# Unrolled attention steps, zero stores moved to SyncE and to the expert stage, and first-chunk expert results gathered

**Trace summary.** The page is one execution under the profiler, slowest core; times in us unless marked ns, Lnnn a source line. Parts: engine busy times, 40 slices in busy tenths (PEclk is TensorE's granted clock), DMA queues, the critical chain, the costliest instruction groups (busy, mean ns, idle before and its releaser), DMA issues. The chain is left out here.

```text
span 2745.7 us, 50221 instructions
## 1 busy us (share of the span) xinstructions
PE 2257.6 (82%) x14901; PEld 1094.9 (40%) x14901; DVE 1978.8 (72%) x3585; ACT 1731.0 (63%) x3956; POOL 1428.6 (52%) x1577
## 2 busy tenths in 40 slices
PE   2799999899996867897915999999999968589895
PEld 1222222222221337897911222222222213489895
DVE  7778778777875766665676788888888856566476
ACT  1477777777774734564612788888878857256564
POOL 3577777777774567777732221212212201577775
PEclk9799999999998978998955999999999989799997
DMA  5443343334437132233334354343443471333326
GB/s 148 114 113 100 81 130 101 93 89 131 102 83 217 45 92 77 78 84 101 97 86 127 83 140 104 95 130 98 117 118 89 133 192 27 121 77 82 106 79 197
DMA packets 326653, 293.54 MB, mean 107 GB/s; under 512 B 43872, under 2 KB 309432, under 8 KB 326488
## 3 DMA queue, kind: packets, MB, share of 16 engines
q1 hardware_dynamic: 289784, 231.07, 32.9%
q0 software_dynamic: 17728, 36.47, 3.9%
q10 hardware_dynamic: 18992, 24.16, 3.1%
HBM read 153.50 MB, written 136.18 MB: 106 GB/s over the span
## 5 line engine op out<-in xcount | busy, mean ns | idle before, releaser
L934 DVE TENSOR_REDUCE aa_row_max<-aa_a_ps 128x2 f32<-128x1024 f32 x512 | 602.0, 1219 | 208.2 <-PE aa_a_ps L597 200.6
L934 DVE TENSOR_REDUCE ab_row_max<-ab_a_ps 128x2 f32<-128x1024 f32 x512 | 601.7, 1219 | 180.2 <-PE ab_a_ps L597 174.7
L724 ACT ACTIVATE wide_space<-aa_b_ps 128x512 f32<-128x512 f32 x1024 | 575.2, 599 | 241.7 <-PE aa_b_ps L615 214.5
L724 ACT ACTIVATE wide_space<-ab_b_ps 128x512 f32<-128x512 f32 x1024 | 575.1, 599 | 187.5 <-PE ab_b_ps L615 161.2
L1747 ACT ACTIVATE f_hiddenT<-f_up_ps,wide_space 128x128 f32<-128x128 f32 x1192 | 339.9, 368 | 254.1 <-PE f_down_ps L1714 241.7
L825 POOL TENSOR_TENSOR wide_space<-wide_space,aa_band 128x576 f32<-128x576 f32 x256 | 359.7, 1405 | 215.4 <-ACT wide_space L724 215.2
L615 PE MATMUL aa_b_ps<-aa_q_stack,aa_k_stack 99*128 99x512 bf16 x1024 | 371.3, 397 | 77.8 <-ACT wide_space L724 53.0
L615 PE MATMUL ab_b_ps<-ab_q_stack,ab_k_stack 99*128 99x512 bf16 x1024 | 367.3, 393 | 71.8 <-ACT wide_space L724 50.4
L1664 POOL DMA_INDIRECT results_dram<-f_ys,f_return_to x298 | 327.7, 1100 | 90.8 <-issue 60.7
L1704 PE MATMUL f_up_ps<-f_xsT,wide_space 128*128 128x128 f32 x2384 | 330.4, 283 | 35.1 <-DVE wide_space L1787 32.3
L1478 POOL DMA_INDIRECT sorted_dram<-rows_space,rt_slot_of x256 | 270.7, 1057 | 125.3 <-issue 76.3
(11 more groups left out here) (268 smaller groups left out, 2650.7 us busy)
## 6 DMA issues: line engine op xcount, KB each, us to landing
f_xs<-sorted_dram SPq DMA_DIRECT2D x298, 65.0 KB, 1.9
aa_q_parts_dram<-rows_space SPq DMA_DIRECT2D x48, 384.0 KB
aa_k_stack<-aa_k_parts_dram SPq DMA_DIRECT2D x96, 192.0 KB
aa_q_stack<-aa_q_parts_dram SPq DMA_DIRECT2D x96, 192.0 KB
ab_q_parts_dram<-rows_space SPq DMA_DIRECT2D x48, 384.0 KB, 6.7
ab_k_stack<-ab_k_parts_dram SPq DMA_DIRECT2D x96, 192.0 KB
ab_q_stack<-ab_q_parts_dram SPq DMA_DIRECT2D x96, 192.0 KB
rows_space<-results_dram SPq DMA_DIRECT2D x32, 512.0 KB, 6.6
```

Source lines behind the costliest of these rows:

```text
L724: nc.scalar.activation(probs[:, slot % (2 * GROUP), c, :], b_ps[:, c % 2, :], ACT.Exp).then_inc(exp_done, 1)
L934: nc.vector.reduce_max(by_head[:, GROUP * g + 2 * i:GROUP * g + 2 * i + 2, c], a_ps[:, 2 * i:2 * i + 2, :], AX.X).then_inc(max_taken, 1)
```

**Old kernel.**

| | us |
|---|---|
| median of 3 runs (lowest, highest) | 2738.49 (2737.82, 2738.90) |
| the profiled execution's own time | 2747.53 |
| its span | 2745.7 |
| PE busy | 2257.6 (82%) |
| DVE busy | 1978.8 (72%) |
| ACT busy | 1731.0 (63%) |
| POOL busy | 1428.6 (52%) |
| sorted rows scattered by POOL (L1478) | 270.7 in 256 issues |
| results sent back by POOL (L1664) | 327.7 in 298 issues |

**Computes.**

```python
x = x + attn_a(layernorm(x))   # x: 16 x 512 x 128, 16 heads of 8, relative position bias
x = x + ffn(layernorm(x))
x = x + attn_b(layernorm(x))   # 16 heads of 8, no position bias
x = x + ffn(layernorm(x))

def ffn(x):                    # 8 experts, top 2 of each row, 128 -> 512 -> 128
    probs = softmax(x @ gate_w.T)
    topk_probs, topk_idx = top_k(probs, 2)
    hidden = relu(einsum('th,ehf->tef', x, w1) + b1)
    all_out = einsum('tef,efh->teh', hidden, w2) + b2
    gathered = take_along_axis(all_out, topk_idx[:, :, None], axis=1)
    return sum(gathered * topk_probs[:, :, None], axis=1)
```

**Change tried.** All attention steps are unrolled, so their waits are constants. The zeros of the first layer are stored in 13 parts by SyncE, one each in the steps 0 to 12 of the first attention; those of the second layer go to a second `sorted_dram`, in 13 parts during the first expert stage, and the second attention stores none. More scatters of chunk 0 are issued in the attention. In the expert stage the results of the first chunk (39 tiles) are stored by SyncE in sorted order into `first_dram` and gathered by 32 indirect DMAs of GpSimd; the others go back as before. GpSimd issues 16 gathers, then all 32 scatters of chunk 2, then 16 gathers in turns with results. Routing of chunk 2 ends at step 42, not 48. Piece 2 is added within the expert loop; for pieces 3 to 7 ScalarE scales both halves and VectorE adds them.

```diff
         def steps(eng, step, after=None):
-            for s in (-2, -1, 0):
-                step(Step(s), s % 2, lambda stage, s=s: active(stage, s))
-                if after is not None:
-                    after(s)
-            with eng.Fori(0, (BATCH - 4) // unrolled) as reg:
-                for i in range(unrolled):
-                    step(Step(1 + i, unrolled, reg), (1 + i) % 2, lambda stage: True)
-            for s in range(BATCH - 3, BATCH + 1):
+            for s in range(-2, BATCH + 1):
                 step(Step(s), s % 2, lambda stage, s=s: active(stage, s))
...
+                    if load and 0 <= st.first < ZERO_STORES:
+                        sp.wait_ge(tables.marked, 4)
+                        clear_sorted(sp, router.xs_dram, tables.zeros, st.at(lambda s: s * ZERO_WORDS), zeros_stored)
...
-                    if s == BATCH - 3:
-                        router.clear_sorted(act)
...
-                        router.begin_scatter(pool, 10 if biased else 20)
+                        router.begin_scatter(pool, 15 if biased else 25)
...
+def clear_sorted(sp, sorted_dram, zeros, first, stored):
+
+    rows = sorted_dram.rearrange("(p s) e -> p (s e)", p=P)
+    part = rows[:, first:first + ZERO_WORDS] if isinstance(first, int) else rows[:, bass.ds(first, ZERO_WORDS)]
+    runs = part.rearrange("p (n e) -> p n e", e=ZERO_RUN)
+    run = zeros[:].rearrange("p (o e) -> p o e", o=1)
+    sp.dma_start(runs, run.broadcast_to([P, ZERO_WORDS // ZERO_RUN, ZERO_RUN])).then_inc(stored, 16)
...
-        ROUTE_STEPS = {18: 0, 21: 1, 24: 2, 29: 3, 36: 4, 44: 5, 48: 6}
-        FIND_STEP, EXP_STEP, COUNT_STEP = 53, 19, 33
-        FETCH_STEPS = {88: 0, 90: 1}
-        COMBINE_STEP = 96
-        BACK_FIRST = 24
-        LAST_PIECES = CHUNK_START[2] // PIECE
+        ROUTE_STEPS = {18: 0, 20: 1, 23: 2, 27: 3, 33: 4, 39: 5, 42: 6}
+        FIND_STEP, EXP_STEP, COUNT_STEP = 47, 19, 31
+        FETCH_STEPS = {137: 2, 138: 3}
+        COMBINE_STEP = 104
+        GATHER_FIRST = 16
+        CLEAR_STEPS = {4 + 10 * i: i for i in range(ZERO_STORES)}
+        LATE_STEP, LATE_PIECE = 141, CHUNK_START[1] // PIECE
+        LAST_PIECES = LATE_PIECE + 1
...
+                def store(n):
+
+                    sp.wait_ge(ys_ready, n + 1)
+                    tiles = first_dram.rearrange("(s p) e -> s p e", p=P)
+                    sp.dma_start(tiles[n], ys[:, n % YS_RING, :]).then_inc(returned[group_of(n)], 16)
...
                 def step(s, on):
+                    if 0 <= s - 1 < SLOT_START[1]:
+                        store(s - 1)
                     if on(AHEAD) and s + AHEAD >= AHEAD - 2:
                         load(s + AHEAD)
+                    if next_sorted is not None and s in CLEAR_STEPS:
+                        clear_sorted(sp, next_sorted, tables.zeros, CLEAR_STEPS[s] * ZERO_WORDS, next_cleared)
...
-                for n in range(BACK_FIRST):
-                    give_back(n)
-                done = BACK_FIRST
-                for n in range(2 * CHUNK_TILES[2]):
-                    scatter(2, n, n + 1)
+                def gather(n):
+
+                    if n == 0:
+                        pool.wait_ge(gather_ready, 1)
+                        for g in range(GROUPS_OF[0]):
+                            pool.wait_ge(returned[g], 16 * group_sizes[g])
+                        for c in range(2):
+                            pool.wait_ge(scattered[c], 16 * 2 * CHUNK_TILES[c])
+                    t, i = n // 2, n % 2
+                    nc.gpsimd.indirect_dma_start(
+                        out=returned_rows[:, t // PIECE, t % PIECE, i * EMBD:(i + 1) * EMBD], out_offset=None,
+                        in_=first_dram, in_offset=bass.IndirectOffsetOnAxis(ap=gather_of[:, i, t:t + 1], axis=0)
+                    ).then_inc(gathered[t // PIECE], 16)
+
+                for n in range(GATHER_FIRST):
+                    gather(n)
+                scatter(2, 0, 2 * CHUNK_TILES[2])
+                done = SLOT_START[1]
+                for n in range(GATHER_FIRST, 2 * CHUNK_TILES[0]):
                     give_back(done)
+                    gather(n)
                     done += 1
                 for n in range(done, total):
                     give_back(n)
...
                 for j in range(LAST_PIECES, PIECES):
-                    act.wait_ge(pieces_loaded[j % 4], 16 * 2 * (j // 4 + 1))
-                    for t in range(PIECE):
-                        share, n = returned_rows[:, j % 4, t, EMBD:2 * EMBD], j * PIECE + t
-                        last = nc.scalar.activation(share, share, ACT.Copy, scale=gates[:, 1, n:n + 1])
-                    last.then_inc(second_scaled, 1)
+                    act.wait_ge(pieces_loaded[j % 4], loads_of(j))
+                    for i in range(2):
+                        for t in range(PIECE):
+                            share, n = returned_rows[:, j % 4, t, i * EMBD:(i + 1) * EMBD], j * PIECE + t
+                            last = nc.scalar.activation(share, share, ACT.Copy, scale=gates[:, i, n:n + 1])
+                        last.then_inc(scaled, 1)
...
                     for i in range(2):
+                        dve.wait_ge(scaled, 2 * (j - LAST_PIECES) + i + 1)
+                        last = nc.vector.tensor_tensor(x_rows, x_rows, returned_rows[:, j % 4, :, i * EMBD:(i + 1) * EMBD],
+                                                       ALU.add)
```

More of the change, by code:

```diff
@@ L65 @@
 LOADS = 4
-ZERO_ROWS = 3
-ZERO_STORES = sum(1 + (n % ZERO_ROWS > 0) for n in SLOT_TILES)
+ZERO_STORES = BATCH - 3
+ZERO_WORDS = SLOT_START[-1] * ROW_WORDS // ZERO_STORES
+ZERO_RUN = ZERO_WORDS // 5
+assert ZERO_STORES * ZERO_WORDS == SLOT_START[-1] * ROW_WORDS and 5 * ZERO_RUN == ZERO_WORDS
 ONES_WORD = float(np.array([0x3F803F80], np.uint32).view(np.float32)[0])
@@ L284, in attention_phase @@
         load = Load(nc, sems, ctx, *load_args) if load_args else None
+        zeros_stored = router.zeros_stored
         first_part = BATCH * TILES // LOADS
@@ L386, in attention_phase, with steps @@
         PAIRS = HEADS * TILES // 2
-        def steps(eng, step, unrolled=2, after=None):
-            for s in (-2, -1, 0):
-                step(Step(s), s % 2, lambda stage, s=s: active(stage, s))
-                if after is not None:
-                    after(s)
-            with eng.Fori(0, (BATCH - 4) // unrolled) as reg:
-                for i in range(unrolled):
-                    step(Step(1 + i, unrolled, reg), (1 + i) % 2, lambda stage: True)
-            for s in range(BATCH - 3, BATCH + 1):
+        def steps(eng, step, after=None):
+            for s in range(-2, BATCH + 1):
                 step(Step(s), s % 2, lambda stage, s=s: active(stage, s))
@@ L1178, in __init__ @@
         self.tile_starts = sb("tile_starts", [P, EXPERTS, max(CHUNK_TILES)])
-        self.zeros = sb("zeros", [P, ZERO_ROWS * ROW_WORDS])
+        self.zeros = sb("zeros", [P, ZERO_RUN])
         self.places_int = None
@@ L1252, in __init__ @@
         self.gates = sb("gates", [P, 2, ALL_TILES])
+def clear_sorted(sp, sorted_dram, zeros, first, stored):
[4 more added lines that the diff above has]
+    sp.dma_start(runs, run.broadcast_to([P, ZERO_WORDS // ZERO_RUN, ZERO_RUN])).then_inc(stored, 16)
 class Router:
-    def __init__(self, nc, sems, norm_space, tag, spaces, tables, space, x_sb, mv_all, rstd, ident, xs_dram,
+    def __init__(self, nc, sems, norm_space, tag, spaces, tables, space, x_sb, mv_all, rstd, ident, xs_dram, zeros_stored,
                  w1, b1, w2, b2):
@@ L1277, in __init__ @@
         self.returned_rows = spaces.rows[:, 0:ALL_TILES * EMBD].rearrange("p (n t e) -> p n t e", t=PIECE, e=2 * EMBD)
-        self.zeros_stored = sem("zeros_stored")
+        self.zeros_stored = zeros_stored
         self.x_normT = self.last_rows.rearrange("p (i q) -> p i q", q=SEQ)
@@ L1323, in temp @@
         return self.temps[:, i * size:(i + 1) * size].rearrange("p (t e) -> p t e", e=EXPERTS)
[L1325 to L1336, removed]
     def mark_rows(self, dve, lo, hi):
@@ L1468, in route @@
                 last = nc.vector.tensor_scalar(self.slot_of[:, i, span], self.slot_f[:, i, span], float(ROW_WORDS),
-                                               float(1 - i), ALU.mult, ALU.add)
+                                               float(ROW_WORDS * P * SLOT_START[c] + 1 - i), ALU.mult, ALU.add)
             last.then_inc(self.routed, 1)
@@ L1478, in scatter @@
             self.nc.gpsimd.indirect_dma_start(
-                out=self.xs_dram[c].rearrange("s (e o) -> (s e) o", o=1), in_=self.rows[:, t, part], in_offset=None,
+                out=self.xs_dram.rearrange("s (e o) -> (s e) o", o=1), in_=self.rows[:, t, part], in_offset=None,
                 out_offset=bass.IndirectOffsetOnAxis(ap=self.slot_of[:, i, t:t + 1], axis=0)).then_inc(self.scattered[c], 16)
@@ L1484, in begin_scatter, with ffn_phase @@
             pool.wait_ge(self.routed, 1)
-            pool.wait_ge(self.zeros_stored, 16 * ZERO_STORES)
```

(72 more changed lines are left out.)

**Estimate beforehand.** Four places were taken to set the end where the change acts, each priced alone: 42 + 31 + 12 - 6 + 3 = 82 us, so 2738.5 - 82 = 2656 us, range 2632 to 2684.

**Outcome.** The edit saved 1.6% of the run time.

| | before | after |
|---|---|---|
| median (lowest, highest), us | 2738.69 (2737.82, 2738.98), 4 runs | 2699.13 (2693.94, 2700.79), 4 runs |
| ratio, 95% interval | | 0.9844 [0.9829, 0.9859] |
| profiled execution, its span, us | 2747.53, 2745.7 | 2693.94, 2692.1 |
| instructions | 50221 | 44412 |

The change saves 39.6 us where 82 were forecast. The profiled execution of before was 9 us over its median, that of after 5 us under it, so differences between the two traces add up to 53.6 us, not 39.6, and a stage's difference between traces is a few us uncertain.

What follows compares the result with a forecast made beforehand.

Steps and rivals of the forecast that it cites:

- The zeros: Both attentions: ScalarE's queue, held by a zero store, is freed and nearly all its idle time comes back, minus 42 us.
- TensorE's stall at chunk 2: Expert loops: TensorE's 13.56 us wait for chunk 2's first sorted tile and its slow restart go, two layers, minus 31 us.
- The ends: After the expert loops: ScalarE scales five pieces, first layer ends near 1406, minus 12 us; second layer, no change.
- The plus of 6 us: Expert loops: piece 2's adds slow 8 steps in either loop by about 0.35 us, plus 6 us.
- The unrolling: Attention steps: unrolled ones slightly shorter in the second attention, no shorter in the first; minus 3 us, within plus or minus 10.

**Why the forecast of 2656 us missed 2699 us.**

The main cause of the measured gain is that ScalarE's queue is no longer held by the zero stores: with that part alone the kernel took 2701.3 us, 39.3 us less than the runs beside it, and the whole change saves 39.6. Why it is not twice that: in the kernel after, GpSimd's queue of indirect DMAs sets the end of both expert stages. The change gives that queue about as much work as before and a wait of 13.13 us, so TensorE's shorter loop ends in a longer wait for GpSimd. The saving is 1.6%, and the forecast gave a chance of only 0.01 to a time within 2% of before.

**The zeros, forecast minus 42 us: right.** Before, one zero store held ScalarE's queue for 17.1 us, and its next exponential came after 21.99 us idle. The stores moved alone brought 39.3 us. The step that issued them shrank by 23.6 us in the first attention and by 22.3 in the second, 1.6 and 1.8 us more than the waits of 21.99 and 20.5. TensorE also restarted slowly: in the two stretches of 18 us that held the stall of the first attention its granted clock averaged 0.81 and 0.52, and was 1.00 in the stretches on either side. 26 stores of 745 KB held SyncE's queue for 0.87 us at most each. The engine, the size of a store and its place in time were changed together, so which of them made the queue time small is open.

**TensorE's stall at chunk 2, forecast minus 31 us: wrong, and the step that failed.** The forecast took 13.56 us of idle TensorE and a slow restart off each layer, and let the end follow TensorE, on the ground that "GpSimd's total shrinks by 7 issues a layer, so no new backlog forms". The stall did go away, and the expert loop of the second layer, from its first multiply to its last, shrank by 11.3 us, from 331.1 to 319.8. But the new queue was set against the old one, and not against the loop that was to get shorter, and the wait that a gather brings was left out.

Before, VectorE's sums behind TensorE's last tile ended the stage, and GpSimd's results came 2 us before VectorE needed them in the second layer and 15 us in the first; more than that could not be gained without a shorter path through GpSimd. From the scatters of chunk 1 on GpSimd issued 245 indirect DMAs in the second layer in 341.4 us, one each 1.39 us and never idle for more than about 0.3 us, and ended 7.8 us after TensorE. After, it has 238 issues at 1.41 us and one wait of 13.13 us, as a gather may start only when all 39 tiles of the first chunk are computed and stored: 349.2 us. It also starts 3.8 us later, as the scatters of chunk 1 wait 16.1 us for their places instead of 9.4. So its path is 11.6 us longer, TensorE is done 26.5 us before it, and the tail behind it is as long as it was (24.7 and 24.3 us): the stage grew by 11.2 us.

Two runs show that GpSimd's queue is the cause. With zeros and unrolling but the old expert stages the kernel took 2696.4 us, ratio 0.9842 [0.9822, 0.9863] against 0.9844 [0.9829, 0.9859] for the whole change: the gathers, the new order and the new sums together are worth nothing that can be told from zero. And with the 32 gathers of a layer and their wait taken off GpSimd (plain loads by SyncE, other rows) the time fell to 2663.4 us, 35.7 us lower. That is 33.0 us below the kernel with the old expert stages, where the forecast had 37 for all that the change does there: with GpSimd's queue out of the way, and the gathers' work left out with it, the rest of the forecast nearly came true.

The stall was also misplaced. TensorE stood for the 96th tile of each stage and not for chunk 2's first, the 111th: the load of that tile was behind a fetch of returned results in SyncE's queue, which waited for chunk 2's last scatter. The change moved that fetch too.

**The ends, forecast minus 12 us and none: wrong in how they come about.** The forecast counted from TensorE's last tile to VectorE's last sum or statistic, 39.3 us before in the first layer and 27 forecast; it took 40.3. ScalarE was to scale five pieces in one go from the last tile on; in the kernel after it did three, waited 14.23 us (first layer) and 20.96 us (second) for the last results, and did two. That the first stage gave 10.2 us all the same, close to the 12, is luck: GpSimd had 15 us to spare there, and its own path grew by 4.7 (448.9 to 453.6 us from the attention's last maxima to its last issue). The second stage's 11.2 us takes it back. The plus of 6 us for the piece added within the loop was beside the point, since the loop was not what ended last.

**The unrolling, forecast minus 3 us within 10: right within its bounds.** Alone it brought 10.2 us (0.9965 [0.9949, 0.9981]), on top of the moved zeros 4.9 us, which the intervals do not tell from zero. The second attention's two steps took 100.71 us looped and 100.58 unrolled. The gain was in the first attention, where the forecast saw none. A step there takes about 52.5 us or 54 to 55, in either form, and how often each comes differs from kernel to kernel; what decides it was not tried.

The Trainium skill, Perfetto Trace Analysis, "Identifying the Most-Contended Engine", goes by occupancy, which for GpSimd it holds to be a fair measure of how close the engine is to its limit. Here the trace does not agree: in the kernel after, GpSimd counted as busy for 53% of the span and 15.7 of 20 us in the expert loop, less than TensorE, and yet its path ended last. 0.30 us lay between its issues and its queue had no room; the start-to-start time of 1.4 us is what bounds it. The same page of the Trainium skill, "DMA Optimizations", says that balancing DMAs over the engines that can issue them may help where descriptor generation is the bottleneck. The run with SyncE's plain loads agrees as far as it goes, by 35.7 us: the loads took other rows, so it is no replacement for the gathers.

**What to carry to other kernels.**

Before a stall is priced, ask which other path ends close behind it, and by how much: that distance (15 us in the first layer here, 2 in the second) is all that removing the stall can bring. For an engine that issues DMAs one after another, multiply the number of issues by their start-to-start time, add the waits that the new order gives it, and hold the sum against the stage, whatever its busy share says. Swapping 39 returned results for 32 gathers on the same queue made it no shorter here, as a gather that must wait for a whole chunk puts a hole into that queue. A load can stand behind an unrelated wait in its own queue: look at what that queue issues next when the stall ends. Plain stores can be issued by an engine with nothing else to do: the same zeros cost 20.5 to 22 us of idle ScalarE an attention from its own queue, and under 1 us of queue time each in 13 parts on SyncE's.

**What the runs showed of the hardware.**

- Issuing one large store of zeros held ScalarE's queue for 16.3 to 17.1 us; parts of 745 KB, spread out, held SyncE's for 0.37 to 0.87 us, a median of 0.41.
- Indirect DMAs of GpSimd follow each other at 1.39 to 1.41 us on average, 1.1 us busy and 0.30 us between, alike for scatters into DRAM (1072 ns), results sent back (1123 ns) and gathers out of DRAM (about 1075 ns).
- Constant waits in place of register waits, and no loop, took 5,829 instructions off (50,221 to 44,392) and 10.2 us (0.9965 [0.9949, 0.9981]). A step of the second attention stayed at 50.3 us on average: there those instructions ran in the shadow of other work.
